# Moving the last block of a shared expert into the next stage, and making ternary weights later on other engines

**Trace summary.** The page is one execution under the profiler, slowest core; times in us unless marked ns, Lnnn a source line. Parts: engine busy times, 40 slices in busy tenths (PEclk is TensorE's granted clock), DMA queues, the critical chain, the costliest instruction groups (busy, mean ns, idle before and its releaser), DMA issues. The chain is left out here.

```text
span 1528.3 us, 22265 instructions
## 1 busy us (share of the span) xinstructions
PE 1390.0 (91%) x7576; PEld 888.0 (58%) x7577; DVE 859.1 (56%) x1705; ACT 535.3 (35%) x1101; POOL 372.6 (24%) x363
## 2 busy tenths in 40 slices
PE   5999999988999899999999999348999999899996
PEld 2666666664566556666666666125556654477774
DVE  2999999975443122222222222389867754677774
ACT  4444555423111022222222222123344332457675
POOL 2232444320573000000000000687230000044444
PEclk8999999978999999999999999579999999999999
DMA  4444545526521011111111111500110000000001
GB/s 160 169 170 159 176 175 168 201 60 226 187 100 55 14 35 44 46 45 45 48 41 48 41 48 38 183 28 28 31 48 6 1 0 11 1 1 15 14 29 56
DMA packets 68242, 112.65 MB, mean 74 GB/s; under 512 B 8768, under 2 KB 53952, under 8 KB 64064
## 3 DMA queue, kind: packets, MB, share of 16 engines
q1 hardware_dynamic: 62016, 94.78, 18.6%
q0 software_dynamic: 6144, 16.79, 3.5%
HBM read 79.82 MB, written 31.72 MB: 73 GB/s over the span
## 5 line engine op out<-in xcount | busy, mean ns | idle before, releaser
L1511 POOL DMA_INDIRECT m_got<-outs,slot x64 | 63.8, 997 | 555.1 <-POOLq L1909 482.5
L985 DVE TENSOR_TENSOR ro_h<-ro_bB,ro_sl 128x512 f32<-128x512 f32 x72 | 49.8, 692 | 224.2 <-PE ro_bB L934 224.2
L1881 POOL TENSOR_TENSOR q_hr<-q_hf,q_hr 128x512 fp32r<-128x512 f32 x64 | 84.0, 1322 | 287.1 <-ACT q_hr L1722 287.1
L480 DVE TENSOR_TENSOR_SCAN a_dcy<-a_gbc,a_ident 128x2048 f32<-128x2048 f32 x32 | 143.3, 4477 | 11.4 <-DMA a_gbc<-gd 7.3
L929 PE MATMUL ro_bA<-Win,ro_xT 128*128 x288 | 138.3, 603 | 0.5 <-issue 0.3
L941 PE MATMUL ro_bO<-Wout,ro_hT 128*128 x576 | 136.2, 379 | 0.9 <-DVE ro_hT L978 0.9
L941 PEld LDWEIGHTS ro_bO<-Wout,ro_hT 128*128 128x128 f32 x576 | 109.4, 190 | 46.1 <-issue 35.0
L934 PE MATMUL ro_bB<-Wsw,ro_xT 128*128 x288 | 135.4, 593 | 0.0
L978 DVE COPY ro_hT<-ro_bH 128x512 f32<-128x512 f32 x72 | 49.8, 691 | 102.8 <-PE ro_bH L914 102.8
L574 POOL TENSOR_TENSOR a_qk<-a_eb,a_rb 128x512 f32<-128x512 f32 x32 | 61.4, 1920 | 169.5 <-ACT a_eb L379 169.2
L965 ACT ACTIVATE ro_yo<-ro_bO 128x256 f32<-128x256 f32 x72 | 27.6, 384 | 207.9 <-PE ro_bO L941 207.9
(11 more groups left out here) (235 smaller groups left out, 2593.4 us busy)
## 6 DMA issues: line engine op xcount, KB each, us to landing
a_gbc<-gd SPq DMA_DIRECT2D x32, 1024.0 KB, 4.7
rows<-a_zero SPq DMA_DIRECT2D x8, 1152.0 KB, 10.3
ro_xg<-rows SPq DMA_DIRECT2D x72, 128.0 KB, 2.0
outs<-ro_yo SPq DMA_DIRECT2D x72, 128.0 KB, 1.7
Wout<-in_w_out SPq DMA_DIRECT2D x9, 512.0 KB, 10.4
a_xt<-in_xTt SPq DMA_DIRECT2D x8, 512.0 KB, 3.6
X<-in_x SPq DMA_DIRECT2D x8, 512.0 KB, 5.7
Win<-in_w_in SPq DMA_DIRECT2D x8, 512.0 KB, 10.6
```

The costliest lines, as they stand in the source:

```text
L480: v.tensor_tensor_scan(dcy[:, :], gbc[j % 2][:, :], ident16[:, :], 0.0, ALU.mult, ALU.add).then_inc(d_done, 1)
L1511: pool.indirect_dma_start(out=got[q % 2][k][:, t, :], out_offset=None, in_=mem["outs"], in_offset=bass.IndirectOffsetOnAxis(ap=slot[:, k, ...
L1881: pool.tensor_tensor(hr[:, 1, f % 4, :], hf[f % 2][:, :], hr[:, 0, f % 4, :], ALU.subtract).then_inc(hl_done, 1)
```

**Starting point.**

| | us |
|---|---|
| time before, median of 3 runs | 1530.05 (1527.07 to 1531.82) |
| the profiled execution's own time | 1530.49 |
| its span in the trace | 1528.3 |
| PE busy | 1390.0 (91%) |
| DVE busy | 859.1 (56%) |
| ACT busy | 535.3 (35%) |
| POOL busy | 372.6 (24%) |

**Reference program.**

```python
x = layernorm(x + linear_attention(x))                  # x: 4 x 1024 x 256, float32
# mixture of experts: 8 experts, top 2 of each token, and a shared expert that sees every token
x = layernorm(x + silu(x @ w_in_s.T) * (x @ w_sw_s.T) @ w_out_s.T + sum_e routed_e(x))
# memory: forward and backward through two layers h = h + silu(h @ W + b) for all tokens,
# one AdamW step on W1, b1, W2, b2, then the queries are read with the new weights
x = layernorm(x + read(new_params, x @ Wq + bq))
# MLP with ternary weights
def quantize(W):
    gamma = mean(abs(W))
    return clip(round(W / (gamma + 1e-5)), -1, 1)
x = layernorm(x + relu(x @ quantize(W1).T + b1) @ quantize(W2).T + b2)
```

**Patch.** The shared expert's stage handles seven blocks instead of eight. The eighth is computed at the start of the memory stage: TensorE runs its matmuls into the ring's banks, ScalarE the SiLU, VectorE the product and the addition to `X`. The shared weights stay in memory for that, in `Ws`. The ternary weights are loaded after the third block's keys were read (the second matrix into the place of `Ws`), summed by VectorE at the end of block 4, scaled and rounded by ScalarE at the end of block 5 and cut by VectorE in block 6. GpSimd only fetches.

```diff
@@ -700,8 +700,8 @@
                     pe.matmul(bR[:, 0:NT * E8], tri[:, :], both[:, :, :].rearrange("p t e -> p (t e)"), start=True, stop=True)
                     pe.matmul(bR[:, NT * E8:2 * NT * E8], ones[:, :], both[:, :, :].rearrange("p t e -> p (t e)"), start=True, stop=True).then_inc(counted, 1)
 
-                for i in range(NB * FC + 2):
-                    if i < NB * FC:
+                for i in range(NS * FC + 2):
+                    if i < NS * FC:
                         up(i)
                     if i == 4:
                         count()
@@ -1085,6 +1096,7 @@
                 for dst, name in ((W2, "m_W2"), (W2T, "m_W2T"), (Wq, "m_Wq")):
                     sp.dma_start(dst[:, :, :], io[name].rearrange("(g p) n -> p g n", p=P)).then_inc(wx_in, 16)
                 sp.dma_start(bq[:, :], io["m_bq"]).then_inc(wx_in, 16)
+                sp.wait_ge(k_read, 2 * 3)
                 sp.dma_start(T1[:, :, :], io["t_W1T"].rearrange("(g p) n -> p g n", p=P)).then_inc(tern_in, 16)
                 sp.dma_start(T2[:, :, :], io["t_W2T"].rearrange("(g p) n -> p g n", p=P)).then_inc(tern_in, 16)
 
@@ -1115,6 +1127,8 @@
                 def rates(q):
                     if q >= 1:
                         pe.wait_ge(th1_read, 2 * q)
+                    else:
+                        pe.wait_ge(eo_read, 2)
                     b = pair(q - 1, LR)
                     for g in range(G):
                         mm = pe.matmul(b[0][:, :], lr_w[:, g, :], tokens(q)(g), start=(g == 0), stop=(g == G - 1))
@@ -1184,17 +1198,33 @@
                 def queries(j, b):
                     plane(pe, b, Wq, tokens(j)).then_inc(q_ready, 1)
 
-                pe.wait_ge(init, 5)
+                def mean(q):
+                    pe.wait_ge(sums_done, 2)
+                    pe.matmul(pair(q - 1, LR)[1][:, 0:2], ones[:, :], sums[:, :], start=True, stop=True).then_inc(mean_ready, 1)
+
+                pe.wait_ge(init, 6)
                 for k in range(2):
                     pe.matmul(gW[k][:, :], zb[:, 0:P], zb[:, :], start=True, stop=False, skip_group_check=True)
+                q = NB - 1
+                for f in range(FE):
+                    if f == 3:
+                        pe.wait_ge(eh_done, 1)
+                    for b, W, ready in ((ring[f % 3][0], Win_s, ea_ready), (ring[f % 3][1], Wsw_s, eb_ready)):
+                        for g in range(G):
+                            mm = pe.matmul(b[:, :], W[:, g, f * P:(f + 1) * P], tokens(q)(g), start=(g == 0), stop=(g == G - 1))
+                        mm.then_inc(ready, 1)
+                pe.wait_ge(eh_done, FE)
+                for k in range(4):
+                    for f in range(FE):
+                        mm = pe.matmul(ring[1][k // 2][:, (k % 2) * D:(k % 2 + 1) * D], hs[f][:, k * P:(k + 1) * P], Wout_s[:, f, :],
+                                       start=(f == 0), stop=(f == FE - 1))
+                    if k % 2 == 1:
+                        mm.then_inc(eo_ready, 1)
                 turn_x(0)
                 pe.wait_ge(w_in, 16 * 6)
                 keys(0)
                 targets(0)
                 rates(0)
-                pe.wait_ge(sums_done, 2)
-                pe.matmul(pair(-1, LR)[1][:, 0:2], ones[:, :], sums[:, :], start=True, stop=True).then_inc(mean_ready, 1)
-                pe.wait_ge(gam_done, 1)
                 first(0)
                 pe.wait_ge(wx_in, 16 * 4)
                 for q in range(NB - 1):
@@ -1207,8 +1237,12 @@
                     keys(q + 1)
                     targets(q + 1)
                     rates(q + 1)
+                    if q == TERN:
+                        mean(q + 1)
                     back(q)
                     turn_dz2(q)
+                    if q == TERN:
+                        pe.wait_ge(gam_done, 1)
                     first(q + 1)
                     grad2(q)
                     pe.wait_ge(dh_done, 2 * (q + 1))
@@ -1307,6 +1341,11 @@
                     for g in range(G):
                         act.activation(XT[:, g, j * 512:(j + 1) * 512], b[g][:, :], ACT.Identity, bias=bq[:, g:g + 1]).then_inc(q_read, 1)
 
+                for f in range(FE):
+                    act.wait_ge(ea_ready, f + 1)
+                    if f >= 2:
+                        act.wait_ge(eh_done, f - 1)
+                    act.activation(es[f % 2], ring[f % 3][0][:, :], ACT.Silu).then_inc(es_done, 1)
                 normalize(0)
                 keep_x(0)
                 act.wait_ge(w_in, 16 * 6)
@@ -1328,6 +1367,10 @@
                     if q + 2 < NB:
                         normalize(q + 2)
                     keep_dz1(q)
+                    if q == TERN:
+                        act.wait_ge(gam_done, 2)
+                        for k in range(2):
+                            act.activation(raw[k], raw[k], ACT.Identity, bias=magic[:, 0:1], scale=gam[:, k:k + 1]).then_inc(tern, 1)
                 q = NB - 1
                 act.wait_ge(wx_in, 16 * 4)
                 second(q)
@@ -1452,19 +1495,40 @@
                 v.memset(ones[:, :], 1.0).then_inc(init, 1)
                 v.memset(zb[:, :], 0.0).then_inc(init, 1)
                 v.memset(bsum[:, :], 0.0).then_inc(init, 1)
+                v.memset(magic[:, :], MAGIC).then_inc(init, 1)
                 v.wait_ge(w_in, 16 * 6)
-                v.wait_ge(init, 3)
+                v.wait_ge(init, 4)
                 for g in range(G):
                     v.tensor_scalar(lr_w[:, g, :], ones[:, :], Wlr[:, g:g + 1], None, ALU.mult).then_inc(init, 1)
+                def sum_weights():
+                    v.wait_ge(tern_in, 32)
+                    for k in range(2):
+                        v.tensor_reduce(sums[:, k:k + 1], raw[k], AX.X, ALU.add, apply_absolute_value=True).then_inc(sums_done, 1)
+
+                def weight_scale(q):
+                    v.wait_ge(mean_ready, 1)
+                    v.tensor_scalar(gam[:, :], pair(q - 1, LR)[1][:, 0:2], 1.0 / (4 * D * D), 1e-5, ALU.mult, ALU.add).then_inc(gam_done, 1)
+                    v.wait_ge(gam_done, 1)
+                    v.reciprocal(gam[:, :], gam[:, :]).then_inc(gam_done, 1)
+
+                def ternary():
+                    for k in range(2):
+                        v.wait_ge(tern, k + 1)
+                        v.tensor_scalar(raw[k], raw[k], -MAGIC, 1.0, ALU.add, ALU.min).then_inc(cut_done, 1)
+                    for k in range(2):
+                        v.wait_ge(cut_done, k + 1)
+                        v.tensor_scalar(tern_w[k], raw[k], -1.0, 0.0, ALU.max, ALU.add).then_inc(tern_done, 1)
+
+                for f in range(FE):
+                    v.wait_ge(es_done, f + 1)
+                    v.wait_ge(eb_ready, f + 1)
+                    v.tensor_tensor(hs[f], ring[f % 3][1][:, :], es[f % 2], ALU.mult).then_inc(eh_done, 1)
                 combine(0)
                 scales(0)
-                v.wait_ge(tern_in, 32)
                 for k in range(2):
-                    v.tensor_reduce(sums[:, k:k + 1], raw[k], AX.X, ALU.add, apply_absolute_value=True).then_inc(sums_done, 1)
-                v.wait_ge(mean_ready, 1)
-                v.tensor_scalar(gam[:, :], pair(-1, LR)[1][:, 0:2], 1.0 / (4 * D * D), 1e-5, ALU.mult, ALU.add).then_inc(gam_done, 1)
-                v.wait_ge(gam_done, 1)
-                v.reciprocal(gam[:, :], gam[:, :]).then_inc(gam_done, 1)
+                    v.wait_ge(eo_ready, k + 1)
+                    xk = X[:, 4 * (NB - 1) + 2 * k:4 * (NB - 1) + 2 * k + 2, :].rearrange("p t d -> p (t d)")
+                    v.tensor_tensor(xk, ring[1][k][:, :], xk, ALU.add).then_inc(eo_read, 1)
                 combine(1)
                 scales(1)
                 first(0)
@@ -1473,9 +1537,15 @@
                     if q + 2 < NB:
                         combine(q + 2)
                         scales(q + 2)
+                    if q == TERN:
+                        weight_scale(q + 1)
+                    if q == TERN + 1:
+                        ternary()
                     back(q)
                     if q + 1 < NB:
                         first(q + 1)
+                    if q == TERN - 1:
+                        sum_weights()
 
                 n = 0
 
@@ -1511,24 +1582,8 @@
                             pool.indirect_dma_start(out=got[q % 2][k][:, t, :], out_offset=None, in_=mem["outs"],
                                                     in_offset=bass.IndirectOffsetOnAxis(ap=slot[:, k, 4 * q + t:4 * q + t + 1], axis=0)).then_inc(came[q % 2][k], 16)
 
-                fetch(0)
-                fetch(1)
-                fetch(2)
-                pool.wait_ge(gam_done, 2)
-
-                for k in range(2):
-                    pool.tensor_scalar(raw[k], raw[k], gam[:, k:k + 1], 1.0, ALU.mult, ALU.min).then_inc(tern, 1)
-                fetch(3)
-                for k in range(2):
-                    pool.wait_ge(tern, k + 1)
-                    pool.tensor_scalar(raw[k], raw[k], -1.0, 12582912.0, ALU.max, ALU.add).then_inc(tern, 1)
```

(56 more changed lines are left out.)

**Outcome.** The kernel now needs 2.5% less time.

The changed kernel takes 1492.13 us (median; 1490.12 to 1496.13) against 1530.73 us before, a ratio of 0.9753 (95% interval 0.9736 to 0.9771): 38.6 us less.

What follows compares the result with a forecast made beforehand. TensorE was taken to bound the shared expert's last block, latencies the memory stage's opening. The terms 20.6 + 7.1 + 9.0 - 1 gave 35.7 us less: 1494 us, between 1487 and 1507.

Steps and rivals of the forecast that it cites:

- The shared expert's stage ends 20.6 us sooner.: Shared expert's stage: TensorE is the limit, one block every 20.64 us without a gap; one block fewer saves 20.6 us.
- The opening gets 7.1 us shorter, the shared block included.: Memory stage's opening: bound by latencies with TensorE free, so the shared block fits in; second layer 7.1 us sooner.
- Without GpSimd's passes the first two blocks lose their excess of 9.0 us.: Memory stage's first two blocks: they take 70.78 us, a later one 30.90; without GpSimd's passes 9.0 us should go.
- The late ternary work costs 1 us.: Memory stage, late ternary work: falls into VectorE's idle time and the place of a missing combine; charged 1 us.
- The feared way to 1539 us: Slower kernel: shared block at low clock (18.5 us more), late work stalling TensorE (17), VectorE's stalls staying (9); slower 0.02.

**Why the prediction was right.**

The forecast was 1494 us, from a sum of four terms, and 1492.13 us was measured. The main cause is the ternary weights leaving the opening of the memory stage: with that alone, and all shared blocks in their old stage, the kernel was 29.5 us faster (1499.80 against 1529.28). Moving the shared block alone made it 13.2 us faster (1516.12). Together they give 38.6 (37.2 against the runs of before that stood beside those two), less than the 42.7 of the two. Each on top of the other, the late ternary weights bring 24.0 us and the moved block 7.7, so the ternary weights are the larger part in either order.

What the ternary weights did in the opening can be read from one wait. ScalarE normalizes the second block before it computes the first block's sigmoid, and the second layer needs that sigmoid; so TensorE stood until VectorE had the second block's scales. ScalarE waited 16.72 us for them in the kernel before, 5.97 us with the sums of the weights early but no passes on GpSimd, and not at all with all of the ternary work late.

Read at the stage marks of one profiled execution each, the four terms and the stages between them come to 35.0 us, where 35.7 were forecast. What the measured 38.6 us have beyond that the terms do not explain: the attention stage, where nothing was changed, was 5.2 us shorter in that pair of executions, and it differs by 6 us between executions of the same code. That the forecast lies within 2 us of the measured time is in that part luck.

- **"The shared expert's stage ends 20.6 us sooner."** It does: from its first matmul to the first routed tile it took 174.5 us before and 153.8 with the block moved alone, 20.7 less (155.0 in the profile of the whole change, where the granted clock of the stage's first 8 us was 0.60, against 0.76 before).
- **"The opening gets 7.1 us shorter, the shared block included."** 6.7 us, from 53.7 to 47.0. The chain behind this term came nearly as worked out; counted from the opening's first matmul, VectorE began the first combine at 16.7 us (18.3 forecast), the block's matmuls ended at 24.0 (25.3), the first block was normalized at 25.9 (27.3), its rates ended at 38.1 (39.3), and the second layer began at 47.0 (46.6). But the term holds two large ones of opposite sign, which the forecast did not price apart: the late ternary weights alone take 18.3 us off the opening (to 35.4), and the shared block then puts 11.7 on. So the block does not fit into idle time for free: VectorE multiplies for it until 959.9, when the opening's first matmul was at 943.2, and the first scales come 23.6 us after the opening's first matmul instead of 11.0. Of its 20.7 us, 9.0 remain in these stages with late ternary weights, and 12.4 with early ones, where it put 8.3 on; the times say 7.7 (1499.80 to 1492.13) and 13.2.
- **"Without GpSimd's passes the first two blocks lose their excess of 9.0 us."** 10.4 us. Six idle passes put back into the changed kernel made it 7.8 us slower, with VectorE operations of 4 to 7 us under each of them; with no passes but the sums still early, blocks 0 and 1 took 60.9 us against 70.8.
- **"The late ternary work costs 1 us."** 0.2 us at the blocks that hold it (31.12 against 30.9 us); its parts were 2.27 us for each sum and 1.2 for each VectorE pass, and they fell into VectorE's idle time, as forecast.
- **The feared way to 1539 us** (the shared block at the low clock throughout, the late work in full, the stalls staying) did not come: the granted clock over 943 to 968 was 0.92, the block's 32 upward matmuls took 15.5 us, where 32 times the 0.43 us from one to the next at full clock are 13.8, and no VectorE operation there stood still.

Within the late ternary weights' gain, the kernel with early sums but no passes parts it: the passes cost 53.7 - 42.8 = 10.9 us in the opening and 70.8 - 60.9 = 9.9 in the first two blocks; the sums, their mean and the early loads cost another 7.4 and 2.2. The passes' 10.9 us are nearly the 16.72 - 5.97 = 10.75 us by which ScalarE's wait shrank. Six idle passes in the changed kernel cost only 7.8 us, 4.2 in the opening and 3.4 in the first two blocks. In the opening, the second block's combine was over there before the first pass began, and ScalarE's wait came to 6.43 us; why the passes in the first two blocks cost 3.4 us there and 9.9 before stays open.

The prediction priced the sums at their own 4.47 us. What counted was their place: VectorE could not begin the second block's combine until the mean came back, an idle wait of 11.1 us, and that made the second block's scales later than ScalarE asked for them. Of the 7.4 us, 3.3 are a later start of the chain (the first scales came at 14.3 us instead of 11.0, see below); the other 4.1 come with the sums and this wait.

The gains do not add up, and the stages show two reasons. With the two ternary matrices loaded early, the first scales came 14.4 us after the opening's first matmul; with the loads late, after 11.0. Under a shared block both are hidden (23.8 and 23.6 us), so those 3.4 us can be won only once. They lie in VectorE's wait for the gathered rows of its second addition (4.37 us with the loads early, 0.94 with them late). The sums come after the first scales in the program and cannot delay them; the loads were not moved by themselves.

The second reason is TensorE's clock. With the shared block in the opening, the eight matmuls of the first block's second layer took 5.37 us, and 3.67 without it (granted clock 0.71 of full speed in their first 3 us, against 1.00): 1.7 us, as much as the first two blocks are longer (60.4 against 58.7).

How VectorE stands still under a pass is seen in the kernel with the idle passes: the four-column operation that started at 976.20 ended at 983.58, and the first of the two passes, 7.14 us from 976.41, at 983.55. The Trainium skill says in "SBUF — State Buffer", section "SBUF: two separate sides", that VectorE and GpSimd share a pair of ports, that a GpSimd operation, or a VectorE operation in a two-port mode or with two inputs in SBUF (the latter only against a GpSimd operation that reads SBUF), whichever starts first, has the pair for its whole length, and that the other is fully blocked. At its end the trace agrees for this operation to 0.03 us; at its start it does not, as VectorE's operation is recorded 0.21 us ahead of the pass that held it (GpSimd's spans are rough). No run shows whether this operation was in a two-port mode. Operations on two tensors were let go before the pass was over, as told below; there the measurement decides.

**What to carry to other kernels.**

Look for what an engine off the critical path does to the ones on it: a GpSimd pass that nobody waits for can hold VectorE for most of its length or all of it (VectorE operations of 4 to 7 us under passes of 7.1 us here), and the sign of it in a profile is a tiny operation with a duration of microseconds. Work that a later stage needs is best put where the engine in question idles, and the price to look for is its place in the engine's order, not its own length: a sum of 4.5 us kept VectorE from the next block for 16 us. When a change has two parts that meet in one stage, run each alone: here the opening's 7 us were 18 won by one part and 12 lost by the other, and a right total does not tell which part earned it.

**What the runs showed of the hardware.**

Small and large VectorE operations stood still under a pass alike (four columns for 7.38 us, 512 columns for 5.4), but the end of the standstill depends on the kind of operation. In the kernel with the idle passes, the tensor-by-scalar operations (`TENSOR_SCALAR`) went on just when the pass ended (983.58 and 990.75, the passes ending at 983.55 and 990.72), while those of two tensors were over 1.4 to 2.0 us ahead of it (a pair at 1006.50, the pass at 1008.54; a pair at 1014.51, the pass at 1015.96). In what was left of a pass, further operations of two tensors ran at their usual pace (a pair in 1.28 us from 1036.19, the pass ending at 1038.30). GpSimd's spans are rough, so this is an observation, not a rule.

And a like gap did not always cost the same clock. Before the second layer of block 0 TensorE idled 3.52 us both in the changed kernel and in the one with late ternary weights alone. The granted clock over the next 3 us was 0.71 of full speed in the first, partly at the lower of TensorE's two levels, and 1.00 in the second, although TensorE had been busier before the gap in the first (39.0 of 47 us, against 18.1 of 36).
